# Values shifted in two parts ahead of the half-swap two pairs on, and the rotary scaling placed behind the next normalisation

## Chip, cores and metric

The kernel runs on all 8 cores of one Trainium2 chip. Each core works alone: nothing is exchanged, and cores 0 to 3 (one die) take the first sequence, cores 4 to 7 (the other) the second. All four cores of a sequence compute it whole up to the last attention, where each keeps a quarter of the queries. The metric is the device time in microseconds (us) of the slowest core.

## What is computed

The reference is a chain of eight residual stages on `x` of 2 sequences x 1024 tokens x 128 features: a Mamba block, a small transformer, a single-head attention, the same transformer again, a rotary attention with 16 heads, a linear layer, a 16-head attention with relative bias, and the linear layer again. Only the transformer, which is called twice with the same weights, is touched:

```python
def local_attention(q, k, v):            # windows of 64 tokens; each sees itself and the window before
    ...
    sim = jnp.einsum('bhwid,bhwjd->bhwij', bq, bk)
    sim = jnp.where(mask, -jnp.finfo(sim.dtype).max, sim)
    attn = jax.nn.softmax(sim, axis=-1)
    out = jnp.einsum('bhwij,bhwjd->bhwid', attn, bv)
...
def _layer(x, wqkv, qs, ksc, wo, lg, lb, w1, b1, w2, b2):
    h = shift_token(x)
    q, k, v = jnp.split(h @ wqkv, 3, axis=-1)          # 8 heads of 64
    q, k = l2norm(q) * qs, l2norm(k) * ksc
    q, k = rotary_xpos(q, k)                            # x * cos * scale + rotate_half(x) * sin * scale
    x = x + local_attention(q, k, v) @ wo
    h = layernorm(shift_token(x)) * lg + lb
    a, g = jnp.split(h @ w1 + b1, 2, axis=-1)
    return x + (a * gelu(g)) @ w2 + b2
for l in range(2):
    x = _layer(x, ...)
```

## The kernel before

There is one instruction stream for each engine, written out by hand, and every dependence is a wait on a named semaphore; no scheduler reorders anything. Activations lie with features on the 128 partitions and tokens along the free axis. One call of the transformer works through `UNITS = 4` units (2 layers x 2 groups of 512 tokens), and each unit through `CH = 4` **pairs** (two heads each), so a call has 16 pairs and both calls 32. Pair `n` is pair `c = n % 4` of unit `u = n // 4`. The pair loop is software-pipelined and has the same skeleton on every engine.

For one pair the work passes through these steps (the line numbers are those of the profile):

- TensorE `project` (L880): q and k of the pair into two PSUM banks. ScalarE `evacuate` copies them to `xs` (L1043) and squares them to `sq` (L1045).
- SyncE `swap` (L812): four DMAs of 32 partitions copy `xs` to `xw` with the two halves of each head exchanged, for the sine part of the rotation.
- VectorE `rotate_own` (L1136, the cosine part, waits for `sq`), `rotate_swapped` (L1144 waits for the DMAs; L1147 adds).
- TensorE `norm` (L889), ScalarE `inverse_norm` (L1051, L1053), VectorE `normalise` (L1154), which writes the pair's q and k to `qk`.
- TensorE `scores` (L897 writes the mask, L902 the products), ScalarE `exps` (L1058), TensorE `attend` (L925, 32 matmuls), VectorE `output` (L1161, L1164), TensorE `turn` (L934), ScalarE `turned` (L1064).

The values of a unit are projected by TensorE `values` (L868) in two halves of two 128-token tiles each and copied to `va` by ScalarE (L1036). Because a window also sees the window before it, `attend` takes its second operand from `vs`, a copy of `va` moved on by half a tile. SyncE `shift_values` writes `vs` with two DMAs (L818, L819) and, for the second token group of a layer, a third (L821) that brings the last tile of the group before. `attend` waits for all of them.

The rest of a unit, the **tail**, is computed during the next unit's pairs: `outer` (L942, the output projection) and `add_attention` (L1170 to L1174) at its pair 0, `centre` (L949), `variance` (L954), ScalarE `inverse_deviation` (L1072, L1074) and VectorE `scale` (L1180, L1183, which is the layernorm's scaling) at its pair 1, `hidden` (L965), `gelus` and `out_` (L972) at its pair 2. At pair 3, where `near(n)` holds, the next unit's values are projected. The tail of a call's last unit has nothing to run beside.

The names in the diff: `near(n)` is true at pair 3 of the units 0, 1 and 2 of a call, so 3 times in a call and 6 in all. `tail and c == 1` inside the loop also holds 6 times. `values_moved` is the count that `v_shifted` has reached when a unit's copies have all landed, 16 for each DMA. Small PSUM results share two rings of two banks; a piece waits until the piece two places before it in a fixed list (`pieces`) has been read. The piece two before the second half of the values is `o`, the attention result of pair 3.

Of the kernel before, what the change touches and what calls it, by code (L numbers as in the profile page):

```python
# [21 lines left out]
P = 128  # L22
B, S = 1, 1024
GW = 512
NG = B * S // GW
# [23 lines left out]
CH = HEADS // 2  # L49
# [36 lines left out]
def build(nc, ins, out):  # L86
    ctx = ExitStack()
    with ctx:
# [626 lines left out]
        def near(n):  # L715

            return n % CH == CH - 1 and (n + 1) % PAIRS > 0

        def ahead(n):

            return n % PAIRS + 2 < PAIRS and n % CH != CH - 2

        class Transformer:
# [72 lines left out]

            def values_moved(self, u):

                return 80 * (u // 2) + (80 if u % 2 else 32)

            def sp(self, sp, k):
                sp.dma_start(maskb[:, :, :], ins["maskb"]).then_inc(self.tab_loaded, 16)
                if k == 0:
                    sp.dma_start(rotl[1][:, :, :, :], ins["rot"]).then_inc(wl_loaded, 16)

                def swap(n):
                    sp.wait_ge(self.xs_done, n + 1)
                    need(sp, self.rot_done, 3 * n - 1)
                    for b in range(2):
                        for h in range(2):  # L810
                            to, of = h * DH + b * 32, h * DH + (1 - b) * 32
                            sp.dma_start(xw[to:to + 32, :, :], xs[of:of + 32, :, :]).then_inc(self.swapped, 16)  # L812

                def shift_values(u):
                    g = u % NG
                    sp.wait_ge(self.v_copied, 2 * u + 2)
                    need(sp, self.pv_ready, CH * (u - 1))
                    sp.dma_start(vs[0:HALF, g, :, :, :], va[0:HALF, g, :, :, :]).then_inc(self.v_shifted, 16)  # L818
                    sp.dma_start(vs[HALF:P, g, 1:4, :, :], va[HALF:P, g, 0:3, :, :]).then_inc(self.v_shifted, 16)  # L819
                    if g:  # L820
                        sp.dma_start(vs[HALF:P, g, 0, :, :], va[HALF:P, g - 1, 3, :, :]).then_inc(self.v_shifted, 16)  # L821

                first, last = k * PAIRS, (k + 1) * PAIRS - 1
                swap(first)
                shift_values(first // CH)
                swap(first + 1)
                for n in range(first, last + 1):
                    u, c = divmod(n, CH)
                    if near(n):
                        swap(n + 1)  # L830
                    if ahead(n):
                        swap(n + 2)
                    if near(n):
                        shift_values(u + 1)

            def pool(self, p, k):
                for l in range(DEPTH):
# [15 lines left out]
            def pe(self, pe, k):  # L853
# [9 lines left out]
                def values(u, i):  # L863
                    if i == 0:
                        pe.wait_ge(self.shifted, 2 * u + 2)
                    g, b = u % NG, take("v", u, i)
                    for t in (2 * i, 2 * i + 1):
                        mm = pe.matmul(bank[b + t % 2], hA[:, self.layer(u), g * GW + t * P:g * GW + (t + 1) * P],  # L868
                                       wl[:, self.layer(u), WL_QKV + 2 * CH * P:WL_QKV + 3 * CH * P], start=True, stop=True)
                    mm.then_inc(self.v_ready, 1)  # L870

                def project(n):
                    u, c = divmod(n, CH)
                    pe.wait_ge(self.shifted, 2 * u + 2)
                    need(pe, self.rot_done, 3 * n - 2)
                    if c == 0 and n % PAIRS and (u - 1) % UNITS:
                        pe.wait_ge(self.u_done, HC * (u - 1))
                    for j in range(2):
                        w = WL_QKV + (j * CH + c) * P
                        mm = pe.matmul(bank[self.PROJ + j], wl[:, self.layer(u), w:w + P],  # L880
                                       hA[:, self.layer(u), u % NG * GW:(u % NG + 1) * GW], start=True, stop=True)
                    mm.then_inc(self.proj_ready, 1)

                def norm(n):
                    pe.wait_ge(self.sq_done, n + 1)
                    need(pe, self.exp_done, n)
                    for j, h in ((0, 0), (1, 1), (1, 0), (0, 1)):
                        r = slice(h * DH, (h + 1) * DH)
                        mm = pe.matmul(bank[self.NORM + j][r, :], headw[r, :], sq[r, j, :], start=True, stop=True)  # L889
                    mm.then_inc(self.norm_ready, 1)  # L890
# [95 lines left out]
                for n in range(first, last + 1):  # L986
                    u, c = divmod(n, CH)
                    tail = u % UNITS > 0
                    scores(n)
                    if n > first:  # L990
                        turn(n - 1)
                    if tail and c == 1:
                        centre(u - 1)
                    if tail and c == 2:
                        for i in range(3):
                            hidden(u - 1, i)
                    if near(n):
                        project(n + 1)
                        attend(n)
                        values(u + 1, 0)  # L1000
                        norm(n + 1)
                        project(n + 2)
                        values(u + 1, 1)
                        continue
                    if n < last:
                        norm(n + 1)
                    if tail and c == 1:
                        variance(u - 1)
                    attend(n)
                    if ahead(n):  # L1010
                        project(n + 2)
                    if tail and c == 0:
                        outer(u - 1, 0)
                        outer(u - 1, 1)
                    if tail and c == 2:
                        out_(u - 1)
# [10 lines left out]
            def act(self, a, k):  # L1027
# [19 lines left out]
                def inverse_norm(n):  # L1047

                    x = ps[:, self.NORM:self.NORM + 2, :]
                    a.wait_ge(self.norm_ready, n + 1)  # L1050
                    a.activation(x, x, ACT.Ln, bias=cols[:, 1:2], scale=NORM_SCALE).then_inc(self.rv_ready, 1)  # L1051
                    a.wait_ge(self.rv_ready, 2 * n + 1)
                    a.activation(x, x, ACT.Exp, bias=cols[:, 2:3], scale=-0.5).then_inc(self.rv_ready, 1)  # L1053
# [37 lines left out]
                for n in range(first, last + 1):  # L1091
                    u, c = divmod(n, CH)
                    tail = u % UNITS > 0
                    exps(n)
                    if n > first:
                        turned(n - 1)
                    if tail and c == 1:
                        square_centred(u - 1)
                    if tail and c == 2:
                        gelus(u - 1)  # L1100
                    if near(n):
                        evacuate(n + 1)
                        values(u + 1, 0)
                        inverse_norm(n + 1)
                        evacuate(n + 2)
                        values(u + 1, 1)
                        continue
                    if n < last:
                        inverse_norm(n + 1)
                    if tail and c == 1:  # L1110
                        inverse_deviation(u - 1)
                    if ahead(n):
                        evacuate(n + 2)
# [6 lines left out]
            def dve(self, v, k):  # L1120
# [91 lines left out]
                for n in range(first, last + 1):  # L1212
                    u, c = divmod(n, CH)
                    tail = u % UNITS > 0
                    if near(n):
                        rotate_own(n + 1)
                        output(n)
                    if tail and c == 2:
                        for j in (2, 0, 1):
                            gate_hidden(u - 1, j)  # L1220
                    if n < last:
                        rotate_swapped(n + 1)
                        if tail and c == 1:
                            scale(u - 1)
                        normalise(n + 1)
                    if not near(n):
                        output(n)
                    if n + 2 <= last and c != CH - 2:
                        rotate_own(n + 2)
                    if tail and c == 0:  # L1230
                        add_attention(u - 1)
                    if tail and c == 2:
                        add_ffn(u - 1)
# [1075 lines left out]
```

## Time and profile before

| | |
|---|---|
| median of 3 runs | 1185.5 us (1179.49 to 1185.7) |
| the profiled execution | 1186.46 us |
| its span on the slowest core (core 6) | 1184.7 us (cores: 1171.8 to 1184.7) |
| around the span | 1.8 us |
| TensorE busy | 984.0 us, 83% |
| VectorE, ScalarE busy | 610.4 us (52%), 544.2 us (46%) |
| first call of the transformer | about 177 to 412 us |
| second call | about 474 to 706 us |

All readings are of core 6. An engine's idle time only counts where the chain of work that ends last runs through it, and a wait is named after what came last. The profile also gives the clock granted to TensorE, as a share of its full 2.4 GHz; the other level is 1.2 GHz. Matmuls are pipelined, so one shows as starting a little before the one ahead of it ends.

### The profile page before, as it was taken

To read this page: it belongs to the slowest core of one execution; us is meant where nothing else is said; L and a number is where in the kernel's file an instruction comes from. 1 tells how busy PE (TensorE), PEld (TensorE's weight loads), DVE (VectorE), ACT (ScalarE), POOL (GpSimd) and SP (SyncE) were. 2 spreads that over 40 slices of the span, in tenths; PEclk is the share of its full clock that TensorE was granted. 3 is DMA by queue.
4 is the path that set the end of the run, shared out by engine and by line. 5 is a ranking of instruction groups with operands and counts; after the bars stand their busy time and mean duration, and the time that the engine had idled before them with its cause. 6 is when DMAs were issued, how large, how long until landed. Compare 5 with 4: busy or idle time off the path is not lost. (4 is left out here: it accounts for less than half of the span.)

```text
span 1184.7 us, 14904 instructions; the slowest of 8 cores (1171.8 to 1184.7 us)
## 1 busy us (share of the span) xinstructions
PE 984.0 (83%) x5785; PEld 494.0 (42%) x5785; DVE 610.4 (52%) x901; ACT 544.2 (46%) x745; POOL 124.7 (11%) x101
## 2 busy tenths in 40 slices
PE   5579768788989667878898967799999996599996
PEld 2336433443444223334443423542222222388885
DVE  1568655446455231554654524588888813543341
ACT  2433215546555223555554522037676772345452
POOL 1136833000000040000000012000000004000000
PEclk8879978889999978999998998899999998799999
DMA  6200023223131000332313103820000002100000
GB/s 194 86 1 1 0 80 85 62 65 68 37 72 36 1 14 9 86 75 52 68 36 72 37 2 125 114 35 1 1 1 1 1 1 81 41 1 1 2 1 8
DMA packets 19608, 48.97 MB, mean 41 GB/s; under 512 B 5209, under 2 KB 11793, under 8 KB 17681
## 3 DMA queue, kind: packets, MB, share of 16 engines
q1 hardware_dynamic: 19538, 48.01, 17.1%
q8 instruction: 47, 0.77, 0.3%
q14 instruction: 23, 0.19, 0.1%
HBM read 21.46 MB, written 1.72 MB: 20 GB/s over the span
## 5 line engine op out<-in xcount | busy, mean ns | idle before, releaser
L2048 DVE TENSOR_REDUCE ra_mx<-ps 128x1 f32<-128x512 f32 x256 | 162.2, 686 | 46.3 <-PE ps L1891 46.3
L1993 ACT ACTIVATE ra_pt<-ps 128x1024 f32<-128x1024 f32 x128 | 123.7, 1022 | 42.9 <-PE ps L1908 42.8
L1891 PE MATMUL ps<-ra_ks,ra_qs 72*128 72x512 bf16 x256 | 91.0, 386 | 7.2 <-DMA ra_ks<-parts 6.3
L880 PE MATMUL ps<-hA,wl 128*128 128x512 f32 x128 | 77.0, 732 | 6.7 <-DMA rot<-in_rot 3.2
L1908 PE MATMUL ps<-ra_qs,ra_ks 73*128 73x512 bf16 x256 | 75.6, 380 | 4.6 <-ACT ra_pt L1993 4.5
L1136 DVE TENSOR_TENSOR ab<-ps,rot 128x1024 f32<-128x1024 f32 x32 | 39.1, 1223 | 72.9 <-ACT sq L1045 49.8
L889 PE MATMUL ps<-sq,headw 64*64 64x512 f32 x256 | 63.6, 615 | 9.1 <-ACT pt L1058 9.1
L1921 PE MATMUL ps<-ra_pt,ra_vc 128*32 128x512 f32 x512 | 68.2, 605 | 0.6 <-ACT ra_pt L1993 0.6
L1058 ACT ACTIVATE pt<-ps 128x1024 f32<-128x1024 f32 x32 | 32.8, 1025 | 67.9 <-PE ps L902 67.9
L1043 ACT ACTIVATE xs<-ps 128x1024 f32<-128x1024 f32 x32 | 32.7, 1022 | 64.8 <-PE ps L880 64.8
L925 PE MATMUL ps<-vs,pt 128*64 128x65 f32 x512 | 40.7, 239 | 23.0 <-DMA vs<-va 21.7
L1422 PE MATMUL ps<-cm_qm,cm_kk 128*128 128x32 f32 (+7 forms) x256 | 55.5, 327 | 4.0 <-DVE cm_bm L1651 4.0
L1144 DVE TENSOR_TENSOR ab<-xw,rot 128x1024 f32<-128x1024 f32 x32 | 39.5, 1236 | 35.2 <-DMA xw<-xs 35.2
L925 PEld LDWEIGHTS ps<-vs,pt 128*64 128x64 f32 x512 | 36.3, 151 | 48.2 <-issue 48.2
L1051 ACT ACTIVATE ps<-ps,cols 128x1024 f32<-128x1024 f32 x32 | 34.8, 1088 | 45.9 <-PE ps L889 45.9
L1535 ACT ACTIVATE cm_pt<-ps 128x64 f32<-128x64 f32 (+3 forms) x64 | 26.2, 409 | 62.7 <-PE ps L1430 62.5
L965 PE MATMUL ps<-xcf,wl 128*128 128x512 f32 x96 | 46.1, 633 | 5.7 <-DVE xcf L1183 5.7
L1446 PE MATMUL ps<-cm_pt,cm_vc 128*128 128x32 f32 (+7 forms) x256 | 50.5, 325 | 0.0
L1891 PEld LDWEIGHTS ps<-ra_ks,ra_qs 72*128 72x128 bf16 x256 | 21.0, 97 | 70.3 <-DVE ra_mx L2048 36.0
L1154 DVE SCALAR_TENSOR_TENSOR qk<-ps,ab 128x1024 f32<-128x1024 f32 x32 | 39.2, 1224 | 17.2 <-ACT ps L1053 16.0
L1422 PEld LDWEIGHTS ps<-cm_qm,cm_kk 128*128 128x128 f32 x256 | 42.3, 195 | 11.9 <-issue 8.0
L1863 PE MATMUL ps<-ra_wo,ident 128*128 128x256 f32 (+1 forms) x132 | 47.1, 465 | 0.0
(266 smaller groups left out, 1795.1 us busy)
## 6 DMA issues: line engine op xcount, KB each, us to landing
xw<-xs SPq DMA_DIRECT2D x128, 128.0 KB, 2.3
vs<-va SPq DMA_DIRECT2D x8, 520.0 KB, 4.6
rot<-in_rot SPq DMA_DIRECT2D x2, 2048.0 KB, 16.8
wl<-in_wl SPq DMA_DIRECT2D x2, 1606.5 KB, 16.5
vs<-va SPq DMA_DIRECT2D x8, 390.0 KB, 5.9
ra_qs<-parts SPq DMA_DIRECT2D x12, 192.0 KB
parts<-ra_pc SPq DMA_DIRECT2D x6, 256.0 KB, 2.1
cm_w<-in_cm_w SPq DMA_DIRECT2D x1, 1536.0 KB, 8.0
```

The source lines that it names most:

```text
L880: mm = pe.matmul(bank[self.PROJ + j], wl[:, self.layer(u), w:w + P], hA[:, self.layer(u), u % NG * GW:(u % NG + 1) * GW], start=True, stop ...
L889: mm = pe.matmul(bank[self.NORM + j][r, :], headw[r, :], sq[r, j, :], start=True, stop=True)
L925: mm = pe.matmul(bank[b + h][w * HALF:(w + 1) * HALF, t * (DH + 1):(t + 1) * (DH + 1)], pt[:, h, t * P + w * HALF:t * P + (w + 1) * HALF], ...
L965: mm = pe.matmul(bank[b + x], wl[:, self.layer(u), w:w + P], xcf[:, :], start=True, stop=True)
L1422: mm = pe.matmul(bank[e % 2][:, c0:c0 + q1 - q0], self.kk[:, n % 2, h, j * P:(j + 1) * P], self.qm[:, n % 2, h, q0:q1], start=h == 0, stop ...
L1446: mm = pe.matmul(bank[4 + u % 2][:, self.head_cols(h, q0 - base, q1 - base)], self.vc[:, n % 2, j, h, :], self.pt[:, e % 3, h * self.qw:h ...
L1863: pe.matmul(bank[6][:, 0:width], ident[:, :], self.wo[:, :, :].rearrange("p u f -> p (u f)")[:, 0:width], start=True, stop=True)
L1891: pe.matmul(bank[b], self.qs[0:self.TERMS, u, h, q0:q0 + P], self.ks[0:self.TERMS, u, h, a * GW:(a + 1) * GW], start=True, stop=True)\
L1908: mm = pe.matmul(bank[h], self.ks[0:self.TERMS + 1, u, h, j * P:(j + 1) * P], self.qs[0:self.TERMS + 1, u, h, half * GW:(half + 1) * GW], ...
L1921: mm = pe.matmul(bank[6][32 * h:32 * h + 32, :], self.vc[:, u, j, h, :], self.pt[:, e % 4, h % 2, :], start=j == 0, stop=j == TB - 1, skip ...
L1993: a.activation(self.pt[:, e % 4, :, :], ps[:, 2 * pair:2 * pair + 2, :], ACT.Exp, scale=float(RD) ** -0.5)\
L2048: v.tensor_reduce(self.mx2[:, z % 2, k:k + 1], bank[self.at("row", r)], AX_X, ALU.max).then_inc(self.max_done, 1)
```

## The change

Three orders are changed, in both calls.

1. `shift_values` takes a part `i` and is called twice for a unit: part 0 moves tiles 0 and 1 as soon as the first copy of the values is there, part 1 tiles 2 and 3 after the second. A unit then takes 4 or 5 DMAs, and `values_moved` counts 64 and 80 for them. At a boundary between units both parts are issued ahead of the half-swap of pair `n + 2` and no more behind it; before a call's first unit both stand where the one stood.
2. On TensorE and ScalarE the second half of the values goes ahead of the projection and the evacuation of pair `n + 2`.
3. On VectorE `scale(u - 1)` goes behind `normalise(n + 1)`.

```diff
             def values_moved(self, u):
-                return 80 * (u // 2) + (80 if u % 2 else 32)
+                return 144 * (u // 2) + (144 if u % 2 else 64)
...
-                def shift_values(u):
-                    g = u % NG
-                    sp.wait_ge(self.v_copied, 2 * u + 2)
+                def shift_values(u, i):
+                    g, t = u % NG, 2 * i
+                    sp.wait_ge(self.v_copied, 2 * u + i + 1)
                     need(sp, self.pv_ready, CH * (u - 1))
-                    sp.dma_start(vs[0:HALF, g, :, :, :], va[0:HALF, g, :, :, :]).then_inc(self.v_shifted, 16)
-                    sp.dma_start(vs[HALF:P, g, 1:4, :, :], va[HALF:P, g, 0:3, :, :]).then_inc(self.v_shifted, 16)
-                    if g:
+                    sp.dma_start(vs[0:HALF, g, t:t + 2, :, :], va[0:HALF, g, t:t + 2, :, :]).then_inc(self.v_shifted, 16)
+                    to = min(t + 3, 4)
+                    sp.dma_start(vs[HALF:P, g, t + 1:to, :, :], va[HALF:P, g, t:to - 1, :, :]).then_inc(self.v_shifted, 16)
+                    if g and not i:
                         sp.dma_start(vs[HALF:P, g, 0, :, :], va[HALF:P, g - 1, 3, :, :]).then_inc(self.v_shifted, 16)
...
                 swap(first)
-                shift_values(first // CH)
+                shift_values(first // CH, 0)
+                shift_values(first // CH, 1)
                 swap(first + 1)
                 for n in range(first, last + 1):
                     u, c = divmod(n, CH)
                     if near(n):
                         swap(n + 1)
+                        shift_values(u + 1, 0)
+                        shift_values(u + 1, 1)
                     if ahead(n):
                         swap(n + 2)
-                    if near(n):
-                        shift_values(u + 1)
...
@@ TensorE, near(n)
                         values(u + 1, 0)
                         norm(n + 1)
+                        values(u + 1, 1)
                         project(n + 2)
-                        values(u + 1, 1)
@@ ScalarE, near(n)
                         values(u + 1, 0)
                         inverse_norm(n + 1)
+                        values(u + 1, 1)
                         evacuate(n + 2)
-                        values(u + 1, 1)
@@ VectorE
                         rotate_swapped(n + 1)
+                        normalise(n + 1)
                         if tail and c == 1:
                             scale(u - 1)
-                        normalise(n + 1)
```

Behind `shift_values` the line numbers of the changed kernel are 2 higher. The three places, as the streams hold them:

SyncE's queue at the first boundary (pair 3 to unit 1), before the change. The L812 rows are the half-swaps of pairs 4 and 5, the L818 to L821 rows move the values of unit 1.

```order
L812 DMA xw<-xs 32x1024 [waits tf_rot_done,tf_xs_done]
L812 DMA xw<-xs 32x1024 x3
L812 DMA xw<-xs 32x1024 [waits tf_rot_done,tf_xs_done]
L812 DMA xw<-xs 32x1024 x3
L818 DMA vs<-va 64x2080 [waits tf_v_copied]
L819 DMA vs<-va 64x1560
L821 DMA vs<-va 64x520
```

The same place after the change:

```order
L812 DMA xw<-xs 32x1024 [waits tf_rot_done,tf_xs_done]
L812 DMA xw<-xs 32x1024 x3
L818 DMA vs<-va 64x1040 [waits tf_v_copied]
L820 DMA vs<-va 64x1040
L822 DMA vs<-va 64x520
L818 DMA vs<-va 64x1040 [waits tf_v_copied]
L820 DMA vs<-va 64x520
L812 DMA xw<-xs 32x1024 [waits tf_rot_done,tf_xs_done]
L812 DMA xw<-xs 32x1024 x3
```

The values' DMAs now stand between the swap of pair 4 and that of pair 5, in two parts with a wait each.

ScalarE at the same boundary, from the evacuation of pair 4 to the exponentials of pair 4, before the change:

```order
L1043 ACTIVATE xs<-ps 128x1024 [waits tf_swapped,tf_proj_ready]
L1045 ACTIVATE sq<-ps 128x1024 [waits tf_norm_ready]
L1036 ACTIVATE va<-ps 128x16x64 [waits tf_v_shifted,tf_v_ready,tf_preset]
L1051 ACTIVATE ps<-ps,cols 128x1024 [waits tf_norm_ready]
L1053 ACTIVATE ps<-ps,cols 128x1024 [waits tf_rv_ready]
L1043 ACTIVATE xs<-ps 128x1024 [waits tf_swapped,tf_proj_ready]
L1045 ACTIVATE sq<-ps 128x1024 [waits tf_norm_ready]
L1036 ACTIVATE va<-ps 128x16x64 [waits tf_v_shifted,tf_v_ready,tf_preset]
L1058 ACTIVATE pt<-ps 128x1024 [waits tf_pv_ready,tf_score_ready]
```

The same place after the change:

```order
L1045 ACTIVATE xs<-ps 128x1024 [waits tf_swapped,tf_proj_ready]
L1047 ACTIVATE sq<-ps 128x1024 [waits tf_norm_ready]
L1038 ACTIVATE va<-ps 128x16x64 [waits tf_v_shifted,tf_v_ready,tf_preset]
L1053 ACTIVATE ps<-ps,cols 128x1024 [waits tf_norm_ready]
L1055 ACTIVATE ps<-ps,cols 128x1024 [waits tf_rv_ready]
L1038 ACTIVATE va<-ps 128x16x64 [waits tf_v_shifted,tf_v_ready,tf_preset]
L1045 ACTIVATE xs<-ps 128x1024 [waits tf_swapped,tf_proj_ready]
L1047 ACTIVATE sq<-ps 128x1024 [waits tf_norm_ready]
L1060 ACTIVATE pt<-ps 128x1024 [waits tf_pv_ready,tf_score_ready]
```

The second copy of the values (the second `va`) has moved ahead of the evacuation of pair 5.

VectorE at pair 1 of unit 1, before the change: from the rotation of pair 6 to the attention output of pair 5. `xcf` is what `scale` writes, `qk` what `normalise` writes.

```order
L1144 TENSOR_TENSOR ab<-xw,rot_49 128x1024 [waits tf_swapped]
L1147 TENSOR_TENSOR ab<-ab 128x1024 [waits tf_rot_done]
L1180 SCALAR_TENSOR_TENSOR xcf<-ps,wl,sqf 128x512 [waits tf_rstd_ready]
L1183 TENSOR_SCALAR xcf<-xcf,wl 128x512 [waits tf_y_done]
L1154 SCALAR_TENSOR_TENSOR qk<-ps,ab 128x2x512 [waits tf_rot_done,tf_rv_ready]
L1161 RECIPROCAL rden<-ps 128x8 [waits tf_pv_ready]
L1164 TENSOR_TENSOR otok<-ps,rden 128x2x4x64 [waits tf_turn_ready,tf_o_done]
```

The same place after the change:

```order
L1146 TENSOR_TENSOR ab<-xw,rot_49 128x1024 [waits tf_swapped]
L1149 TENSOR_TENSOR ab<-ab 128x1024 [waits tf_rot_done]
L1156 SCALAR_TENSOR_TENSOR qk<-ps,ab 128x2x512 [waits tf_rot_done,tf_rv_ready]
L1182 SCALAR_TENSOR_TENSOR xcf<-ps,wl,sqf 128x512 [waits tf_rstd_ready]
L1185 TENSOR_SCALAR xcf<-xcf,wl 128x512 [waits tf_y_done]
L1163 RECIPROCAL rden<-ps 128x8 [waits tf_pv_ready]
L1166 TENSOR_TENSOR otok<-ps,rden 128x2x4x64 [waits tf_turn_ready,tf_o_done]
```

The two instructions of `scale` now stand between `normalise` and `output`.

## Rows read from the trace of the kernel before

**Rows 1.** The head of the page: span and cores.

```profile
span 1184.7 us, 14904 instructions; the slowest of 8 cores (1171.8 to 1184.7 us)
```

**Rows 2.** Waits of TensorE over the execution: who waited for whom, us, times, longest.

```profile
PE ps L897 <- DVE qk L1154: 28.0, 20, 3.4
PE ps L925 <- DMA vs<-va: 21.7, 6, 3.9
```

**Rows 3.** Windows: first of six, and their sum; length, busy time (instructions), clock, DMA.

```profile
238.31:250.99 12.68, 8.89 (x46) 4.79 (x46) 4.12 (x5) 4.11 (x4) 0.00 (x0) 0.73 0.27 65
...
sum 74.78, PE 53.05 PEld 28.11 DVE 24.74 ACT 24.68 POOL 0.00; mean PE 8.84 PEld 4.69 DVE 4.12 ACT 4.11 POOL 0.00
```

**Rows 4.** TensorE's timeline, first boundary: start, duration, instruction, count [idle before <-releaser].

```profile
242.10 0.34 PE L925 MATMUL ps<-vs,pt 128*64 128x65 f32 x1 [3.79 <-DMA vs<-va]
244.04 3.68 PE L880 MATMUL ps<-hA,wl 128*128 128x512 f32 x4
247.55 3.60 PE L942 MATMUL ps<-oT,wl 128*128 128x512 f32 x8
...
256.93 0.27 PE L925 MATMUL ps<-vs,pt 128*64 128x65 f32 x1
...
258.01 1.98 PE L880 MATMUL ps<-hA,wl 128*128 128x512 f32 x4
```

**Rows 5.** SyncE's DMA issues in the timeline, same boundary.

```profile
232.47 2.42 SPq L812 DMA_DIRECT2D xw<-xs  x4
234.93 0.59 SPq L818 DMA_DIRECT2D vs<-va  x1
...
236.21 2.05 SPq L821 DMA_DIRECT2D vs<-va  x1
```

**Rows 6.** The page's DMA issues: count, KB each, median us to landing.

```profile
xw<-xs SPq DMA_DIRECT2D x128, 128.0 KB, 2.3
vs<-va SPq DMA_DIRECT2D x8, 520.0 KB, 4.6
```

**Rows 7.** ScalarE's timeline, same boundary.

```profile
227.47 1.02 ACT L1036 ACTIVATE va<-ps 128x1024 f32<-128x1024 f32 x1 [1.11 <-issue]
...
230.42 1.09 ACT L1053 ACTIVATE ps<-ps,cols 128x1024 f32<-128x1024 f32 x1
...
233.24 1.04 ACT L1036 ACTIVATE va<-ps 128x1024 f32<-128x1024 f32 x1
235.22 1.02 ACT L1058 ACTIVATE pt<-ps 128x1024 f32<-128x1024 f32 x1 [0.94 <-PE ps L902]
```

**Rows 8.** VectorE's timeline, same boundary.

```profile
233.62 1.23 DVE L1136 TENSOR_TENSOR ab<-ps,rot 128x1024 f32<-128x1024 f32 x1 [0.20 <-DVE qk L1154]
236.61 1.23 DVE L1144 TENSOR_TENSOR ab<-xw,rot 128x1024 f32<-128x1024 f32 x1 [1.76 <-DMA xw<-xs]
...
240.60 1.23 DVE L1154 SCALAR_TENSOR_TENSOR qk<-ps,ab 128x1024 f32<-128x1024 f32 x1 [1.51 <-ACT ps L1053]
```

**Rows 9.** VectorE's timeline at pair 1 of unit 1.

```profile
259.50 0.75 DVE L1180 SCALAR_TENSOR_TENSOR xcf<-ps,wl,sqf 128x512 f32<-128x512 f32 x1 [3.98 <-ACT sqf L1074]
260.28 0.49 DVE L1183 TENSOR_SCALAR xcf<-xcf,wl 128x512 f32<-128x512 f32 x1
260.68 1.22 DVE L1154 SCALAR_TENSOR_TENSOR qk<-ps,ab 128x1024 f32<-128x1024 f32 x1
...
262.05 0.69 DVE L1164 TENSOR_TENSOR otok<-ps,rden 128x512 f32<-128x512 f32 x1
```

**Rows 10.** ScalarE's timeline at the same pair.

```profile
257.11 1.09 ACT L1053 ACTIVATE ps<-ps,cols 128x1024 f32<-128x1024 f32 x1
```

**Rows 11.** TensorE's timeline at the same pair, and the last such wait of the six.

```profile
261.96 0.39 PE L897 MATMUL ps<-maskb,identb 128*128 128x512 bf16 x1 [1.96 <-DVE qk L1154]
...
263.54 0.66 PE L934 MATMUL ps<-ident,otok 128*128 128x128 f32 x4
...
664.65 0.39 PE L897 MATMUL ps<-maskb,identb 128*128 128x512 bf16 x1 [1.96 <-DVE qk L1154]
```

## The prediction, as put on record before the changed kernel was run

> **What bounds the kernel now.** I took the span and the two transformer calls from the page [rows 1], then the table of waits, then TensorE's timeline through both calls, and then the other engines' around each place where TensorE stood still. The table [rows 2] shows two large waits of TensorE inside the transformer: `attend` for the shifted values, 21.7 us in 6 times, and the scores' mask (L897) for `normalise`, 28.0 us in 20 times. In the timeline the six waits for the DMA stand one at each boundary between units, at `attend` of the new unit's pair 0. Of the 20, six are 1.96 us each, always at pair 2 of a unit that carries a tail: the first and the last of them are shown [rows 11]. The others stand at pairs that the change doesn't order anew. Between these waits TensorE works back to back at a granted clock of 1.00, so in units 1 to 3 of each call it is the bound, and a wait taken from it shortens the span unless another engine is ready to take its place.
>
> A boundary costs more than its wait. After the idle 3.79 us the granted clock falls to its lower level, 1.2 GHz: over the window from the end of `norm` to the next scores it averages 0.73 [rows 3]. `attend` takes from 242.10 to 244.04, 1.94 us to the next start, and `project` 3.51 to the next start; at full clock these are 1.08 (256.93 to 258.01) and 1.98 less an overlap of 0.17, so 1.81 [rows 4]. By `outer` (L942, 8 matmuls in 3.60) the engine is fast again: 3.44 of it pass before the mask of the next scores.
>
> **The boundary, step by step.** Before, SyncE issued the half-swap of pair 5 at 232.47 and only then the values: L818 at 234.93, L821 at 236.21 until 238.26 [rows 5]. `attend` started at 242.10, 7.17 us after the first issue, while `norm` had ended at 238.31.
>
> *Values.* Now part 0 may go when the first copy of the values ends, at 227.47 + 1.02 = 228.49 [rows 7]. It is 2 x 260 + 130 = 650 KB. From 128 KB in 2.3 us and 520 KB in 4.6 [rows 6] I estimate 170 KB per us (392 KB in the 2.3 us between them) and so 1.5 us that don't grow with the size. Part 0 then lands at 228.49 + 1.5 + 3.8 = 233.8. The second projection of the values now runs on TensorE ahead of pair 5's, so ScalarE can copy it right behind L1053, which ends at 231.51, to 232.55 [rows 7]. Part 1 (390 KB) is issued at 232.6 and lands, behind part 0, at about 233.8 + 2.3 = 236.1, or alone at 232.6 + 1.5 + 2.3 = 236.4. That is 2 us ahead of `attend`, at 238.24. The wait should go, all of it.
>
> *What is moved back.* The project and the evacuation of pair 5 pay for this. `project(5)` now ends 1.9 us later, at about 233.05; its copy to `xs` ends at 234.07, against 232.45, and its squares at 235.05. The exponentials of pair 4, queued behind them, started at 235.22 [rows 7]: they are just covered, with 0.15 us to spare. `norm(5)` needs those exponentials and so isn't later. The scores of pair 4 need `normalise(4)`, which nothing delays. VectorE's `rotate_own(5)` goes from 233.62 to 235.1. SyncE issues swap 5 at 234.1 and not 232.47; before, it landed 4.14 us after its first issue (236.61) [rows 5, 8], so now at 238.25, or up to 1 us later if part 1's bytes are still ahead of it. Two more VectorE instructions of 1.23 follow, then `normalise(5)`: it ran at 240.60 behind ScalarE and now runs at 240.8 to 241.8. It ends by 243.0 at worst.
>
> *Who needs it.* Pair 5's scores come after `attend(4)`, `project(6)` and `outer`. From 238.31 these now take 1.08 + 1.81 + 3.44 - 0.07 = 6.26 us, so the scores start at 244.57, still 1.6 us or more behind `normalise(5)`. `attend`'s other inputs were there. ScalarE and VectorE have nothing longer to do in this stretch, 4.1 us each of 12.68 [rows 3]. So TensorE stays the bound, and the two moved parts cost nothing while that slack of 1.6 us lasts; beyond it each us of delay is a us lost, at each of 6 boundaries.
>
> *Price.* The six stretches sum to 74.78 us [rows 3]. At 6.26 each they become 37.6: **37.2 us less**, 21.7 of it the waits and 15.5 the clock. Two further DMA issues for a unit cost SyncE 1.2 us, in which it had nothing else; the first unit of a call (no neighbour waits for its values, the mask waited for `normalise` there) I cost at nothing.
>
> *A rule that speaks against it.* 128 KB lands in 2.3 us and 520 KB in 4.6 [rows 6], so a small DMA is the dearer by the byte and this change makes small ones out of large ones. The Trainium skill ("DMA: Bandwidth & Descriptors", "Rules for kernel authors") says just that: many small transfers should be coalesced into one. By its fixed cost of about 2.0 us for each DMA (same page, "Anatomy of one DMA", fitted on another issue path), an estimate with the two added ones in series would put the last landing 4.0 later, at 240.1, and leave 1.9 us of the wait. The rows show overlapping landings instead: three DMAs issued from 234.93 to 236.21 were all in 7.2 us after the first, of which 1040 KB at the slope above take 6.1: room for one fixed time, not for three. So I let the two fixed times overlap.
>
> **The scaling, step by step.** At pair 1 `scale(0)` stood ahead of `normalise(6)` and waited 3.98 us for ScalarE's `inverse_deviation`, until 259.50; `normalise` ran at 260.68 [rows 9], though its input was ready at 257.11 + 1.09 = 258.20 [rows 10]. Now it runs at 258.24 to 259.47. TensorE comes free when `project(7)` ends, 258.01 + 1.98 = 259.99 [rows 4], and starts the mask at 259.92 where it started at 261.96 [rows 11]: 2.04 less. `scale` starts as before at 259.50 (ScalarE sets it), and the output of pair 5 follows it. `otok` ended at 262.74, 2.06 behind the start of the instruction of 1.22 that stood before the output; with that one gone from there it ends 1.14 sooner, at 261.60. The turn (L934) came 1.58 behind the mask [rows 11], now at 261.50, so it waits 0.1. `hidden` behind it needs `scale`, done at 260.77. That leaves 1.94 us, six times: **11.6 us less**. The gelus' chain on ScalarE starts behind the exponentials of pair 6, which move from 263.70 to about 262.0 (behind the squares of pair 7), 1.7 sooner; `out_` had over 1 us to spare, so 0.2 less of lead doesn't show.
>
> **Sum.** 37.2 + 11.6 = 48.8 us. From this execution's own 1186.46 (span 1184.7 and 1.8 around it) that gives 1137.7. The median of the runs shown is 1.0 us under that execution, less than 0.1%, so I forecast 1138. It's worked out on core 6, the slowest. The waits for the values on cores 0, 3 and 7 are 21.6 to 21.9, so the others move along, though they lose a little less where their clock held.
>
> **Rivals.**
> - *The clock doesn't come back* (0.08). The wait goes but TensorE stays at 1.2 GHz through `attend` and `project`. For: some of the waits for `normalise` stay near by [rows 2]. Against: in front of the slow stretch stands only the 3.79 us that goes [rows 4], and behind a wait of 1.96 us the turn still takes its 0.66 [rows 11]. It would give the waits and the scaling alone, 21.7 + 11.6: 1153.
> - *The swap becomes late* (0.13). Swap 5 queues behind all values' bytes: were they served as one block from 232.6 with the 7.1 us of before, `attend` would wait until 239.7 and the swap would land at 239.7 + 4.1 = 243.8. `normalise(5)` would end at 247.6, 3.0 behind the 244.57: the stretch would be 9.3, the boundaries give 37.2 - 18.2 = 19, in all 30.6: 1156. Against: part 0 has 4 us before part 1 even starts.
> - *`scale` turns late* (0.04): if `output` and `hidden` give the 1.94 back, only 37.2 remain: 1149.
> - *It doesn't do what it says* (0.03): some other release holds `attend` where it stood, for instance the ring's wait of the second values for `output(3)`, and the time is 1185 within a few us.
> - *Slower* (0.02). SyncE stands in the new wait for the second copy of the values with swap 5 behind it. That copy needs the second projection, and this the ring's place that VectorE's output of pair 3 frees; all the next unit hangs on it. Before, pair 5's scores began at 250.99; the new order loses only if swap 5 lands later than 250.99 - 3.8 (L1144, L1147, L1154) = 247.2, that is 9 us behind my 238.25. Each us past it costs 6 in all: 2 us past it and the boundaries lose 12, which the scaling's 11.6 just balance; at 4 us the time is 1199. Nothing in the trace shows a wait of that size on this path.
>
> **How the numbers follow.** The likeliest case has 0.70; its own range is 1131 to 1146, for the landing of the swap (up to 1 us at 6 places, if the slack should fail) and for a clock that differs by some us from run to run (runs 1179.5 to 1185.7). Rivals at 1149, 1153 and 1156 have 0.25 and are taken in, so the range is 1131 to 1158. A difference of 0.5% (6 us) is about what a measurement of this kernel can tell from none. Faster 0.95, same 0.03, slower 0.02.
>
> **What would show it.** Right: `attend`'s wait for `vs<-va` gone from the table of waits or under 1 us in all; the six stretches at about 6.3 us with a clock of 1.00; `scale` with no 3.98 us in front of `normalise`, and the six 1.96 us gone from the mask's wait, which falls from 28 to about 16 us; VectorE's wait for the swap at pair 1 of a unit ends near 238.3 on the old scale. Wrong: a new wait of TensorE for `normalise` at pair 1 of a unit (the swap), a clock under 1.00 in that stretch, or a wait of `turn` or `hidden` over 0.5 us.

## The result, and the profile after

The changed kernel took 1144.8 us in the median of 4 runs against 1185.6 for the kernel before. The comparison leaves out runs in which the cores of one die were held at a lower clock than the others'; its ratio is 0.964, 95% interval 0.960 to 0.968, so 42.4 us less (37.7 to 47.2). Measured again beside two experiments on another chip it was 1139.9 us, ratio 0.961 (0.959 to 0.963). The forecast was 1138, a ratio of 0.960. The profiled execution took 1139.73 us, 46.7 less than the profiled one before, with core 1 the slowest.

```profile
span 1138.0 us, 14926 instructions; the slowest of 8 cores (1125.1 to 1138.0 us)
```

TensorE's waits over the execution, largest first, answer to [rows 2]. Line numbers are 2 higher than before.

```profile
PE ps L899 <- DVE qk L1156: 15.6, 13, 3.4
PE ps L441 <- POOL m_xv L546: 10.9, 6, 2.7
```

The wait for `vs<-va` is no longer in the table at all, and the mask's wait for `normalise` fell from 28.0 us in 20 times to 15.6 in 13. The six stretches from the end of `norm` to the next scores, first and last and their sum, answer to [rows 3]:

```profile
241.16:247.43 6.27, 6.27 (x45) 3.24 (x45) 5.51 (x6) 4.12 (x4) 0.00 (x0) 1.00 0.19 43
...
603.31:609.57 6.26, 6.26 (x44) 3.23 (x45) 5.55 (x6) 4.11 (x4) 0.00 (x0) 1.00 0.17 39
sum 37.64, PE 37.64 PEld 19.46 DVE 33.38 ACT 24.69 POOL 0.00; mean PE 6.27 PEld 3.24 DVE 5.56 ACT 4.11 POOL 0.00
```

TensorE is busy in every part of them and the clock is 1.00: 74.78 us became 37.64. TensorE's timeline of the first, against [rows 4], shows `project` back at 1.98 us where it took 3.68, with no idle time ahead of `attend`:

```profile
241.09 0.27 PE L927 MATMUL ps<-vs,pt 128*64 128x65 f32 x1
...
242.18 1.98 PE L882 MATMUL ps<-hA,wl 128*128 128x512 f32 x4
244.00 3.60 PE L944 MATMUL ps<-oT,wl 128*128 128x512 f32 x8
247.43 0.38 PE L899 MATMUL ps<-maskb,identb 128*128 128x512 bf16 x1
```

SyncE's issues at this boundary, against [rows 5]. Part 0, part 1 and then the half-swap of pair 5:

```profile
231.34 0.50 SPq L818 DMA_DIRECT2D vs<-va  x1
231.88 0.58 SPq L820 DMA_DIRECT2D vs<-va  x1
232.51 0.72 SPq L822 DMA_DIRECT2D vs<-va  x1
235.29 0.46 SPq L818 DMA_DIRECT2D vs<-va  x1
235.80 0.58 SPq L820 DMA_DIRECT2D vs<-va  x1
236.79 2.41 SPq L812 DMA_DIRECT2D xw<-xs  x4
```

Part 1 goes 5.8 us ahead of `attend` (241.09). VectorE at the same place, against [rows 8]:

```profile
237.77 1.23 DVE L1138 TENSOR_TENSOR ab<-ps,rot 128x1024 f32<-128x1024 f32 x1 [1.50 <-ACT sq L1047]
240.99 1.23 DVE L1146 TENSOR_TENSOR ab<-xw,rot 128x1024 f32<-128x1024 f32 x1 [2.00 <-DMA xw<-xs]
...
243.58 1.23 DVE L1156 SCALAR_TENSOR_TENSOR qk<-ps,ab 128x1024 f32<-128x1024 f32 x1
```

The half-swap landed 4.2 us behind its first issue, as before (4.14), so part 1 ahead of it cost it nothing. `normalise(5)` ended at 244.81 and the scores that read it began at 247.43: 2.6 us of slack. At pair 1 of unit 1, against [rows 9] and [rows 11], `normalise` now runs first:

```profile
254.68 1.23 DVE L1156 SCALAR_TENSOR_TENSOR qk<-ps,ab 128x1024 f32<-128x1024 f32 x1 [2.80 <-ACT ps L1055]
255.94 0.75 DVE L1182 SCALAR_TENSOR_TENSOR xcf<-ps,wl,sqf 128x512 f32<-128x512 f32 x1
256.73 0.49 DVE L1185 TENSOR_SCALAR xcf<-xcf,wl 128x512 f32<-128x512 f32 x1
257.13 0.20 DVE L1163 RECIPROCAL rden<-ps 128x8 f32<-128x8 f32 x1
257.37 0.69 DVE L1166 TENSOR_TENSOR otok<-ps,rden 128x512 f32<-128x512 f32 x1
```

and TensorE has one short wait left there, for `output`, 0.28 to 0.31 us at each of the six places:

```profile
258.20 0.63 PE L936 MATMUL ps<-ident,otok 128*128 128x128 f32 x4 [0.28 <-DVE otok L1166]
```

From the start of `project` to that of `hidden` it was 6.02 us (258.01 to 264.03) and is now 4.21 (254.46 to 258.67); over the six places 36.10 became 25.26. So the boundaries gave 37.1 us and the scaling 10.8, 48.0 together. From the first `project` of a call to the next stage's first matmul both calls took 470.1 us before (177.32 to 413.90, 473.88 to 707.41) and 422.4 after (181.93 to 394.31, 451.74 to 661.71): 47.8 less. The rest of the span, where nothing was changed, was 1 us longer in this execution and core (715.6 us against 714.6). That rest differs more between the cores of one execution (703.8 to 714.6 us before), so a time of the slowest core carries some us that have nothing to do with the change, and the length of the two calls is the surer measure. Over the eight cores the calls took 463.8 to 470.2 us before and 422.0 to 424.0 after; their mean fell by 46.3.

### The profile page after: what moved, and what is told of

The parts are those of the page before. It is cut to its first block and busy times, and to the rows that moved or that the text cites. A ratio compares the mean times of both kernels' runs of the same rounds, so it can differ in the third digit from the quotient of the medians.

```text
span 1138.0 us, 14926 instructions; the slowest of 8 cores (1125.1 to 1138.0 us)
## 1 busy us (share of the span) xinstructions
PE 966.3 (85%) x5785; PEld 485.7 (43%) x5785; DVE 611.7 (54%) x901; ACT 544.0 (48%) x745; POOL 124.5 (11%) x101
## 5 line engine op out<-in xcount | busy, mean ns | idle before, releaser
L882 PE MATMUL ps<-hA,wl 128*128 128x512 f32 x128 | 64.8, 629 | 6.7 <-DVE nT L203 6.4
L967 PE MATMUL ps<-xcf,wl 128*128 128x512 f32 x96 | 46.7, 640 | 5.7 <-DVE xcf L1185 5.7
L1424 PEld LDWEIGHTS ps<-cm_qm,cm_kk 128*128 128x128 f32 x256 | 42.4, 195 | 11.9 <-issue 8.0
L514 ACT ACTIVATE m_ev<-ps 128x512 f32<-128x512 f32 x32 | 19.1, 597 | 57.5 <-PE ps L400 57.5
L927 PEld LDWEIGHTS ps<-vs,pt 128*64 128x64 f32 x512 | 32.8, 139 | 26.2 <-issue 26.2
```

The lines of the kernel that those rows point to most:

```text
L967: mm = pe.matmul(bank[b + x], wl[:, self.layer(u), w:w + P], xcf[:, :], start=True, stop=True)
L1424: mm = pe.matmul(bank[e % 2][:, c0:c0 + q1 - q0], self.kk[:, n % 2, h, j * P:(j + 1) * P], self.qm[:, n % 2, h, q0:q1], start=h == 0, stop ...
```

## Experiments

**Each half of the change alone.** The first is the kernel before with only this edit:

```diff
                         rotate_swapped(n + 1)
+                        normalise(n + 1)
                         if tail and c == 1:
                             scale(u - 1)
-                        normalise(n + 1)
```

> The kernel before with nothing but scale behind normalise. Theory A (two gains that add, the scaling's worth 1.8 us at each of 6 pairs): TensorE's six waits of 1.96 us at pair 2 are gone, a wait of turn of about 0.3 us takes their place, the six waits for the shifted values stay at 21.7 us, and the time falls by 11 us, to about 1174 (ratio 0.991). Theory B (the scaling's gain is given back at hidden or turn, and the whole change lives on the boundaries): no change, 1185 us. Theory C (the scaling only pays because the boundary moved first): no change as well, but with the 1.96 us still there.

Measured: 1173.1 us, ratio 0.991 (0.987 to 0.994), 11.1 us less. The six waits of 1.96 us were gone, `turn` waited 0.28 to 0.31, project to `hidden` summed to 25.26, and the values' wait stood where it stood:

```profile
PE ps L925 <- DMA vs<-va: 21.7, 6, 3.8
```

Theory A holds, B and C fall. In the profiled execution the two calls took 455.4 us, 14.7 less and not 10.8: the boundary stretches, where nothing had been changed, summed to 72.0 us and not 74.8, since the granted clock was 0.86 or 0.85 in five of them (0.72 or 0.73 in five before). The second is the changed kernel with this edit taken back:

> The changed kernel with scale put back ahead of normalise. Theory A: the boundaries alone give 37 us, about 1148 us (ratio 0.969), the six stretches from the end of norm to the next scores at 6.3 us with a granted clock of 1.00, and the six waits of 1.96 us for normalise are back. Theory B: the boundaries carry all, 1138 to 1140 us. A rival on the clock: only the 21.7 us of waits come back and attend and project stay at the lower clock, about 1163 us.

Measured: 1154.9 us, ratio 0.975 (0.972 to 0.977), 29.9 us less. The stretches summed to 37.6, as in the changed kernel, so both halves of the boundary's gain came, the clock's too. But 37 us were expected. A part of the rest is on TensorE's clock at the 1.96 us waits, which were back. Windows from `project` to `hidden` in unit 1 and unit 2 of the first call:

```profile
253.98:260.51 6.53, 4.57 (x50) 2.72 (x47) 4.30 (x6) 4.13 (x6) 0.00 (x0) 0.91 0.35 79
303.98:309.98 6.00, 4.04 (x47) 2.15 (x43) 4.30 (x6) 3.71 (x6) 0.00 (x0) 1.00 0.29 66
```

At two of the six places the engine fell to 1.2 GHz behind the same wait of 1.96 us that on core 6 of the kernel before left the clock at 1.00 all six times. Over all eight cores (where this wait is 1.96 to 2.19 us) the clock fell there at 18 of 48 places, and at 1 of 48 in the kernel before. One unit with the fall took 50.03 us (240.68 to 290.71), the next without it 48.39: 1.6 us twice. Both calls together were 34.2 us shorter than before, not 37.1. The profiled executions are 30.8 us apart, since outside the calls, where the kernels are the same, this core's span was 3.4 us longer. The halves add within the intervals: 11.1 + 29.9 = 41 against 42.4 and 46.3 by the two ratios of the whole, and by the two calls 14.7 + 34.2 = 48.9 against 47.8.

**The split taken back.** Everything else kept, `shift_values` as it was, one block behind the second copy:

```diff
                     if near(n):
                         swap(n + 1)
-                        shift_values(u + 1, 0)
-                        shift_values(u + 1, 1)
+                        shift_values(u + 1)
                     if ahead(n):
                         swap(n + 2)
```

> Everything of the change but the split: one block of two or three DMAs, after the second copy of the values, still ahead of the half-swap of pair n + 2, with both engines in the new order. Theory A: the block is issued at about the time of the second copy and lands 7.1 us later, so attend waits about 1.5 us; the half-swap queues behind the block and lands 3 to 5 us late, against 2.6 us by which normalise now leads the scores, so another 0.5 to 3 us go there; the clock holds at 1.00 because no single wait is as long as 3 us. Six boundaries of 2 to 4.5 us: 12 to 27 us slower than the changed kernel, 1152 to 1167 us. Rival (the split is idle, only the place in the queue counts): within 3 us of the changed kernel, 1137 to 1143 us.

Measured: 1149.6 us, ratio 0.972 (0.967 to 0.977), where the changed kernel had 0.964 and, on another chip, 0.961; that is 9 to 13 us. The two calls took 435.7 us, 13.4 more than in the changed kernel, at the low end of my 12 to 27. The rival falls. `attend` waited 0.71 to 1.44 us, 7.0 in all, and the clock held through it. The six stretches summed to 45.1 us:

```profile
239.71 0.24 PE L924 MATMUL ps<-vs,pt 128*64 128x65 f32 x1 [1.42 <-DMA vs<-va]
```

```profile
238.29:246.05 7.76, 6.34 (x45) 3.34 (x45) 4.28 (x5) 4.11 (x4) 0.00 (x0) 1.00 0.47 108
```

The block in front delayed the half-swap, whose issues took 3.62 us (235.85 to 239.47) and which let VectorE go on at 241.59:

```profile
233.63 2.12 SPq L821 DMA_DIRECT2D vs<-va  x1
235.85 3.62 SPq L812 DMA_DIRECT2D xw<-xs  x4
```

Counted from the end of `norm`, VectorE went on 3.5 us later than in the changed kernel. No wait at the next scores came of it, against my 0.5 to 3 us: the slack and `attend`'s own wait of 1.4 us covered it, and `normalise(5)` still ended 0.65 us ahead of the scores. It came out one step later, at `centre` (L948), whose wait for VectorE's shifted tokens was 7.6 us in 8 times where the changed kernel has 3.4 in 2.

**The new order of the engines taken back, the split kept.** Part 1 stands behind the half-swap of pair `n + 2`, and `values(u + 1, 1)` behind `project(n + 2)` and `evacuate(n + 2)` again:

```diff
                         shift_values(u + 1, 0)
-                        shift_values(u + 1, 1)
                     if ahead(n):
                         swap(n + 2)
+                    if near(n):
+                        shift_values(u + 1, 1)
```

> The changed kernel with the second half of the values put back behind pair n + 2 on TensorE and ScalarE, and part 1 of the shift behind the half-swap of pair n + 2; part 0 stays ahead of it. Theory A: part 1 (390 KB) is issued 2.5 us later than now and lands close to attend, which waits 0 to 1.5 us; the clock holds; 0 to 9 us slower than the changed kernel, 1139 to 1149 us. Rival (the new order of the engines is what frees the boundary): attend waits over 3 us again, the clock falls, and the time is above 1160 us.

Measured: 1145.9 us, ratio 0.965 (0.958 to 0.972); its profiled execution took 1137.9. `attend` waited 0.41 to 0.84 us, the six stretches summed to 41.14 with the clock at 1.00:

```profile
236.16 0.24 PE L928 MATMUL ps<-vs,pt 128*64 128x65 f32 x1 [0.46 <-DMA vs<-va]
```

So with part 0 sent early and the old order of the engines, 33.6 of the 37.1 us come back. The new order on TensorE and ScalarE adds 3.5 in the trace, too little for this timing to tell. The kernel without the split shows the other side: the new order and the place in the queue give 29.7 of the 37.1 by themselves (74.8 to 45.1), and the split adds 7.4. Either remedy takes most of the wait, so neither has a share that is its own.

**Only the place in the queue.** `scale` moved, the unsplit block ahead of the half-swap, TensorE and ScalarE as before. It was measured on two chips. On the first the ratio was 1.004 (0.998 to 1.010), with times of the kernel before from 1183.4 to 1224.1 us.

> scale behind normalise and, of the boundary's edits, only the place in SyncE's queue: the unsplit block ahead of the half-swap of pair n + 2, the second half of the values still behind pair n + 2 on TensorE and ScalarE. Theory A: SyncE stands in the wait for the second copy (234.3 on the old scale) and issues the block only 0.6 us earlier than before, so attend still waits about 3.2 us, and the half-swap, issued about 4 us later and behind the block, lands 5 to 7 us later than before, which the slow stretch behind attend hides only in part. The time is that of scale alone, 1174 us, less 0 to 4 or more by up to 15: 1170 to 1190 us. Rival (being ahead in the queue is enough): near the changed kernel, under 1150 us.

> The kernel with scale moved and only the block's place in SyncE's queue changed, once more, for a profile and times that can be read. The first look had attend still waiting 2.5 to 3.2 us at all six boundaries. Theory A: the six stretches sum to 60 to 64 us against 72 with scale alone, a part of which comes back at pair 1 of the unit (centre or the mask waiting for VectorE, which got the half-swap late); the time is 0 to 10 us under scale alone: 1163 to 1174 us. Rival (the late half-swap costs as much as the earlier block gives): 1174 to 1180 us.

Measured the second time: 1165.3 us, ratio 0.983 (0.981 to 0.986), 20 us less than before and 9 less than the scaling alone. The two intervals don't agree, and why is open. The traces do: on cores 0 to 3 of the first execution the two calls took 446.8 to 451.7 us, and on six cores of the second 445.3 to 449.3. The rows are those of core 1; on the slowest, core 2, the first call took 243.0 us and not 225.7, with a lower clock also where no wait stood ahead. On core 1 the wait for the values is nearly whole:

```profile
PE ps L924 <- DMA vs<-va: 17.5, 6, 3.2
```

Being ahead in the queue isn't enough; the rival of 1174 to 1180 falls too, by the second measurement. Three of this core's six stretches, with waits of 3.20, 2.48 and 3.12 us in front of `attend`, show the clock's part:

```profile
236.03:247.27 11.24, 8.04 (x45) 3.99 (x46) 5.69 (x6) 4.12 (x4) 0.00 (x0) 0.85 0.46 113
287.57:298.09 10.52, 8.04 (x45) 3.91 (x45) 5.71 (x6) 4.12 (x4) 0.00 (x0) 0.84 0.44 113
518.70:528.16 9.46, 6.34 (x45) 3.34 (x45) 4.43 (x6) 4.11 (x4) 0.00 (x0) 1.00 0.54 132
```

Where the clock fell, the same 45 matmuls were busy 8.04 us and not 6.34, behind 3.20 us as behind 2.48 (7.7 at two further boundaries). The length of the wait doesn't tell whether it falls: 2.48 us was enough at one boundary and 3.12 wasn't at another. My "no single wait as long as 3 us" for the kernel without the split was therefore no safe reason.

**The slack of the half-swap.** The changed kernel with one wait more:

```diff
+                    if near(n):
+                        sp.wait_ge(self.norm_ready, n + 3)
                     if ahead(n):
                         swap(n + 2)
```

> The changed kernel with one wait more: at a boundary the half-swap of pair n + 2 is not issued before norm of that pair has ended, about 4.4 us later than now. In the changed kernel normalise of that pair ends 2.6 us before TensorE wants the scores. Theory A (TensorE is the bound there, and the half-swap has that slack): 4.4 less 2.6 is 1.8 us at each of 6 boundaries, 11 us slower than the changed kernel, about 1150 us, as a wait of the mask for normalise of 1.8 us, with the clock still at 1.00. Rival (the half-swap is on the path already): 4.4 us at each boundary, 26 us, about 1166 us. Rival (slack is larger than read): no change.

Measured: 1172.9 us, ratio 0.982 (0.973 to 0.991) on a chip where the changed kernel had 0.959 (0.949 to 0.970). The ratios are 27 us apart, with wide intervals, and the profiled executions, 1159.3 and 1140.6, are 18.7 apart. The two calls took 448.5 us on core 7, 26 more than in the changed kernel (422.4). TensorE waits for `normalise` at all six places, 1.65 to 2.97 us; the stretches sum to 53.1, 15.5 more, of which the waits are 14.5. Then `centre` waits, 9.6 us in 7 times where the changed kernel has 3.4 in 2. Another 5.4 us are matmuls that took longer: TensorE was busy 380.4 us in the two calls and not 375.0.

```profile
249.86 0.39 PE L901 MATMUL ps<-maskb,identb 128*128 128x512 bf16 x1 [2.97 <-DVE qk L1158]
...
253.33 0.70 PE L953 MATMUL ps<-hF,centrew 128*128 128x512 f32 x1 [1.23 <-DVE hF L1178]
...
582.08 0.39 PE L901 MATMUL ps<-maskb,identb 128*128 128x512 bf16 x1 [1.65 <-DVE qk L1158]
```

The slack of 2.6 us is there. At the fifth and sixth boundary the mask waited 1.65 and 1.77 us, which is the 4.4 less 2.6 of my theory. At the other four an issue of the late half-swap held SyncE's queue for 1.4 to 1.84 us and not 0.6; it landed 5.0 to 5.5 us behind its first issue and not 4.2, and the mask waited 2.48 to 2.97. But the price that I forecast, 11 us, was far too low. The calls lost 26, just the rival's figure, by another way than the rival's: VectorE, now late, was late for `centre` as well, and matmuls took longer. Behind the slack the price is more than one for one.

**`output` ahead of `scale`.** The remaining wait of 0.3 us is VectorE's `output`, which stands behind `scale`:

```diff
                         normalise(n + 1)
-                        if tail and c == 1:
-                            scale(u - 1)
                     if not near(n):
                         output(n)
+                    if tail and c == 1:
+                        scale(u - 1)
```

> The changed kernel with output of the pair put between normalise and scale. Theory A: turn's wait of 0.3 us for output at pair 2, left by the change, goes at all 6 places and hidden's operand is ready in time (scale ends about 0.6 us before hidden wants it): 1.7 us faster than the changed kernel, about 1138 us, more than the profile can hide but less than the timing can tell. Rival (scale is then late for hidden): a new wait of L967 for scale and no gain or a loss of up to 2 us.

> The changed kernel itself, so that the others of this call can be set against it on one chip: 1138 to 1145 us, 46 us under the kernel before.

> output ahead of scale, once more beside the changed kernel and on one chip. In its profile the wait of turn was gone at all six places (3.9 us and not 4.2 from project to hidden). Theory: 2.0 us faster than the changed kernel, which is 0.2% and may be inside the interval of the timing.

> The changed kernel on the same chip as the other two: 42 to 47 us under the kernel before, 1138 to 1145 us.

Measured, first call: ratios 0.954 (0.944 to 0.965) and 0.959 (0.949 to 0.970), which don't separate the two. Second call, other chip: 1135.5 us, 0.957 (0.955 to 0.959), and for the changed kernel 1139.9 us, 0.961 (0.959 to 0.963). `turn`'s wait was gone at all six places, project to `hidden` 3.86 to 3.89 us:

```profile
257.57 0.66 PE L936 MATMUL ps<-ident,otok 128*128 128x128 f32 x4
```

It is the fastest version, 4.4 us under the changed kernel by the medians, with intervals that overlap by a hair; no time of the one reaches the other's (1132.9 to 1136.0 against 1137.7 to 1140.9). 2.0 us of that are these six places. Another 1.6 stand in the last tail of the first call, where the two kernels wait alike but the clock was at its lower level already at `variance` in the changed kernel (second row, core 6) and not yet here (first row, core 2):

```profile
374.18 1.13 PE L956 MATMUL ps<-sqf,meanw 128*128 128x512 f32 x2 [0.69 <-ACT sqf L1070]
```

```profile
372.74 2.08 PE L956 MATMUL ps<-sqf,meanw 128*128 128x512 f32 x2 [0.69 <-ACT sqf L1070]
```

Whether the new order brings that about isn't shown.

## Why the prediction was right, and where it missed

- *TensorE is the bound at the boundary and keeps it when the wait goes.* Right: 6.27 us for each stretch, worked out as 6.26, sum 37.64 against 37.6. "Back to back" was a little too strong: pair 3 of a unit has waits of 0.6 to 0.7 us for `normalise` and for the exponentials, before and after.
- *The clock's part of it* (15.5 of 37.2). Right on core 6. With no wait, or one of up to 1.4 us when only the split is missing, the clock was 1.00; where 2.5 to 3.2 us stayed it fell in five of six stretches. It isn't the same on every core. The six stretches before summed to 71.2 on core 3, where the clock held at one boundary (9.53 us for one of 3.18 us of wait), and to 76.2 on core 4.
- *Landing of part 1 well before `attend`.* Right: its last DMA was issued at 235.80 and landed 3.2 us later, at 239.0, 2.1 ahead of `attend` (2 forecast). I let the fixed times of the small DMAs overlap, against the Trainium skill's rule of coalescing ("DMA: Bandwidth & Descriptors", "Rules for kernel authors"). The trace agrees with that choice: the five small DMAs were in before `attend`, and unsplit they cost 7 us of wait over the six boundaries.
- *The half-swap lands 4.14 us behind its first issue, `normalise(5)` leads the scores by at least 1.6 us.* Right: 4.20 and 2.6.
- *The scaling gives 1.94 us a place, 11.6 in all.* A little too high: 1.81 and 10.8. The term that was mis-sized is `turn`'s new wait, forecast 0.1, measured 0.28 to 0.31. `otok` ended as worked out, 3.60 us behind the start of `project` (3.59 forecast), but `turn` began 0.14 after that: I left out the hand-over from VectorE to TensorE, at each place.
- *The sum, 48.8.* In the stretches 48.0, in the two calls 47.8, in the profiled time 46.7, by the two ratios 42.4 and 46.3. The first ratio's interval (37.7 to 47.2) ends below the forecast; the second's (43.6 to 49.0) holds it. That the profiled times came so close has some luck in it: the rest of the span was nearly the same on the two slowest cores (714.6 and 715.6 us), and it need not have been. The prediction took one execution's core 6 for all. The mean of the eight spans fell only 45.2 us (1177.1 to 1131.9); a part of the difference is that cores whose clock had held had less to win (35.8 us at the boundaries in the mean, 37.1 between the two slowest).
- *Rivals.* The late half-swap is real as a mechanism but begins only past 2.6 us of delay; then six boundaries of it cost 26 us. "The clock doesn't come back", "`scale` turns late", "it doesn't do what it says" and "slower" didn't occur.

## What to carry to other kernels

Price a wait of the bounding engine with the slow work behind it: here 21.7 us of waiting stood for 37.1. When a transfer is late because it waits for a whole that is made in two parts, send the first part as soon as it exists (33.6 of them without any other change at the boundary), or make the whole earlier and send it ahead of what can wait (29.7). Judge neither by what it adds to the other, 7.4 and 3.5. And on an in-order engine, put what waits for the slowest producer (`scale`) behind everything that is ready, the short `output` included.

## What the runs showed of the hardware

- In the executions read here TensorE's lower clock level followed every idle time of 3.7 us or more at the boundaries, and some of those between 1.96 and 3.4: 2.48 did and 3.12 didn't in one execution. A wait of 1.96 to 2.19 us that had cost the clock at 1 of 48 places cost it at 18 when only the boundaries were made denser. So a wait that was harmless before can cost the clock in a denser kernel.
- One small DMA's issue sometimes holds SyncE's queue for 1.4 to 2.1 us and not 0.6. Two circumstances go with it in these traces. One is the bytes ahead: L821 did so behind 910 KB of values (2.05, 2.12) and took 0.72 us behind 520 KB in the split version; in the kernel without the split the half-swap's first issue, behind the same 910 KB, took 1.71. The other is a load of 16 KB on the queue that the profile calls instruction. In the run with the late swap five issues of the half-swap took 1.4 to 1.84 us, and each had such a load starting within 0.2 us of it; a load comes about every 18 us there. For one of them, the fourth issue of the first boundary, SyncE's row and the DMA packets from 242.3 to 242.6:

```profile
242.32 1.84 SPq L812 DMA_DIRECT2D xw<-xs  x1
```

```profile
q8 instruction: 1, 0.02, 28.0%
```

At the sixth boundary a load started with an issue (623.91 and 623.93) that took its usual 0.54 us, so a load doesn't always hold one; that it is the load that holds the five is likely, not shown.
